# Four gather sums of a graph network: arrivals and free places counted two gathers at a time

### Which function is being tuned?

```python
# layer 2 (twice: h = x @ W1, then x @ W2), with self loops
norm = dinv[src] * w * dinv[dst]
out = jax.ops.segment_sum(h[src] * norm[:, None], dst, num_segments=n_nodes)
...
# layer 3
msg = x[row] * edge_weight[:, None]
x_neigh = jax.ops.segment_sum(msg, col, num_segments=n_nodes)
...
# layer 4
messages = support[src] * edge_vals[:, None]
output = jax.ops.segment_sum(messages, dst, num_segments=input.shape[0])
...
x = _layernorm(x + layer(x, ...), axis=-1)      # four times
```

### What does the change do?

SyncE takes the gathers in pairs. Two neighbouring gathers raise one semaphore between them, and SyncE waits for both landings (32 instead of 16) and raises `arrived` by 2. Places are freed by 2, once the later of the two places is summed, and this wait now stands ahead of the wait for the landings. The table of eight numbers is still read, but only four of them are put through the maximum with 1.

```diff
--- before.py
+++ after.py
@@ -1518,7 +1518,7 @@
         hot = s.sb("hot", [P, RING, P])
         blank = s.sb("blank", [1, F])
         part = s.ctx.enter_context(nc.psum_tensor(f"{name}_part", [P, BANKS, F], FP))
-        gathered = [s.sem(f"gathered{n}") for n in range(BT)]
+        gathered = [s.sem(f"gathered{n}") for n in range(BT // 2)]
         arrived, freed = s.sem("arrived"), s.sem("freed")
         hot_ready, summed = s.sem("hot_ready"), s.sem("summed")
         blank_made, blanked, opened_first, opened, evicted = (
@@ -1540,18 +1540,19 @@
                     records.load(sp)
                 for to, of in fetch:
                     sp.dma_start(to, of).then_inc(fetched, 16)
-                held = [sp.alloc_register(f"{s.name}_done{n}") for n in range(BT)]
+                held = [sp.alloc_register(f"{s.name}_done{n}") for n in range(BT // 2)]
                 sp.sem_inc(freed, BT - LAG)
-                for e in range(EC):
+                for e in range(0, EC, 2):
                     n = e % BT
                     if n == 0:
                         done = at_least_one(sp, held, registers(nc, mybir.EngineType.SP, pairs, T_DONE, e, 1,
-                                                                TILES + 2 * BT))
-                    sp.wait_ge(gathered[n], (e // BT + 1) * 16)
-                    sp.sem_inc(arrived, 1)
-
-                    sp.wait_ge(summed, done[n])
-                    sp.sem_inc(freed, 1)
+                                                                TILES + 2 * BT)[1::2])
+
+                    sp.wait_ge(summed, done[n // 2])
+                    sp.sem_inc(freed, 2)
+
+                    sp.wait_ge(gathered[n // 2], (e // BT + 1) * 32)
+                    sp.sem_inc(arrived, 2)
                 if fetch:
                     sp.wait_ge(fetched, 16 * len(fetch))
 
@@ -1564,7 +1565,7 @@
 
                     pool.wait_ge(freed, e + 1)
                     pool.indirect_dma_start(rows[:, e % BT, :], None, table,
-                                            bass.IndirectOffsetOnAxis(other[:, e, R_ROW:R_ROW + 1], 0)).then_inc(gathered[e % BT], 16)
+                                            bass.IndirectOffsetOnAxis(other[:, e, R_ROW:R_ROW + 1], 0)).then_inc(gathered[e % BT // 2], 16)
 
             @block.scalar
             def _(act):
```

### What does the profiler show before the change?

One profiled execution on the slowest core, in us unless ns is written; L12 is line 12 of the kernel. 1 busy time (PEld: TensorE's weight loads), 2 busy tenths in 40 slices (PEclk: granted clock), 3 DMA queues, 4 the chain that ended last, 5 costly groups with the idle time before them and its releaser, 6 DMA issues. The chain is left out here.

```text
span 4045.2 us, 50465 instructions
## 1 busy us (share of the span) xinstructions
PE 2955.0 (73%) x11557; PEld 1524.4 (38%) x11558; DVE 1759.4 (43%) x4351; ACT 935.2 (23%) x2456; POOL 2835.9 (70%) x3191
## 2 busy tenths in 40 slices
PE   7567666267888755767675788876999989488884
PEld 7444444145555333444432222332333334122221
DVE  8556565467888762222221222264222235122223
ACT  3111111167877641000020000032000014000002
POOL 5677677657777766777766777766777767577773
PEclk8777777589999877666787999987999999699997
DMA  3212110166776253333336777752777751277775
GB/s 114 84 51 69 53 60 26 33 214 202 205 200 200 66 137 92 105 105 106 105 106 183 209 211 207 208 117 80 207 209 205 208 171 66 84 210 209 208 209 171
DMA packets 220081, 576.90 MB, mean 143 GB/s; under 512 B 63335, under 2 KB 67439, under 8 KB 219437
## 3 DMA queue, kind: packets, MB, share of 16 engines
q0 software_dynamic: 170144, 465.11, 40.0%
q1 hardware_dynamic: 49714, 109.17, 8.5%
HBM read 527.32 MB, written 46.77 MB: 142 GB/s over the span
## 5 line engine op out<-in xcount | busy, mean ns | idle before, releaser
L1653 PE MATMUL g_part<-g_rows,g_hot 128*128 x3328 | 1524.6, 596 | 382.7 <-SPq L1551 177.9
L1653 PEld LDWEIGHTS g_part<-g_rows,g_hot 128*128 128x128 f32 x3328 | 650.4, 211 | 1256.2 <-issue 1223.1
L1611 DVE TENSOR_SCALAR g_hot<-k_columns,k_rec 128x128 f32<-128x128 f32 x1248 | 353.6, 362 | 808.3 <-PE g_part L1653 808.3
L675 POOL DMA_INDIRECT edges_by_dst<-fr_records,f_dst_slots x392 | 382.5, 976 | 167.6 <-issue 166.1
L1224 POOL DMA_INDIRECT at_rows<-h_table,k_rec x392 | 387.7, 989 | 152.7 <-issue 80.5
L1595 ACT COPY k_acc<-g_part 128x512 f32<-128x512 f32 (+1 forms) x100 | 53.2, 532 | 1874.8 <-PE g_part L1653 1874.8
L1566 POOL DMA_INDIRECT g_rows<-x_w_neigh,k_rec x392 | 372.4, 950 | 140.6 <-SPq L1554 65.4
L1566 POOL DMA_INDIRECT g_rows<-support,rs_rec_src x392 | 371.6, 948 | 139.7 <-SPq L1554 80.1
L1566 POOL DMA_INDIRECT g_rows<-hidden_scaled_w,k_rec x392 | 371.9, 949 | 138.1 <-SPq L1554 65.9
L1566 POOL DMA_INDIRECT g_rows<-x_scaled_w,k_rec x392 | 371.8, 948 | 132.1 <-issue 127.3
L1270 PE MATMUL at_part<-at_rows,at_hot 128*128 x832 | 363.3, 518 | 109.6 <-ACT at_rows L1247 64.6
(11 more groups left out here) (416 smaller groups left out, 3512.3 us busy)
## 6 DMA issues: line engine op xcount, KB each, us to landing
f_rows<-low_rows SPq DMA_DIRECT2D x28, 896.0 KB
f_x_in<-in_x SPq DMA_DIRECT2D x25, 256.0 KB, 2.7
h_table<-f_h SPq DMA_DIRECT2D x25, 256.0 KB, 2.1
gat_h_all<-h_table SPq DMA_DIRECT2D x5, 1280.0 KB, 18.7
n_x<-in_x SPq DMA_DIRECT2D x25, 256.0 KB, 3.7
x<-n_out SPq DMA_DIRECT2D x25, 256.0 KB
hidden_scaled_w<-k_acc SPq DMA_DIRECT2D x25, 256.0 KB
n_x<-x SPq DMA_DIRECT2D x25, 256.0 KB
```

Of the source, the lines that this page charges most:

```text
L675: pool.indirect_dma_start(by_dst, bass.IndirectOffsetOnAxis(dst_slots[:, j:j + 1], 0), records[:, j, :], None).then_inc(sem, 16)
L1611: dve.tensor_scalar(hot[:, j % RING, :], k.columns[:, 0:P], rec[:, j, R_LOCAL:R_LOCAL + 1], rec[:, j, R_W:R_W + 1], ALU.is_equal, ALU.mult ...
L1653: pe.matmul(part[:, bass.ds(tile[n] % BANKS, 1), 0:width].rearrange("p o f -> p (o f)"), hot[:, j % RING, :], rows[:, bass.ds(place[n], 1) ...
```

### What were the times without the change?

| | |
|---|---|
| time, median of 3 runs | 4047.53 us (4045.86 to 4048.68) |
| profiled execution, its time | 4047.06 us |
| profiled execution, its span | 4045.2 us |
| mean granted TensorE clock | 0.869 of full speed |
| PE busy | 2955.0 us (73%) |
| POOL (GpSimd) busy | 2835.9 us (70%) |
| DVE (VectorE) busy | 1759.4 us (43%) |
| ACT (ScalarE) busy | 935.2 us (23%) |
| first and last gather of g1 | issued at 1566.3 and 2058.3 us |
| first and last gather of g2 | issued at 2152.0 and 2647.4 us |
| first and last gather of g3 | issued at 2815.4 and 3315.9 us |
| first and last gather of g4 | issued at 3490.7 and 3994.0 us |

### What was expected?

The prediction took GpSimd's gather issue, 1.25 us a gather, to bound the four sums. Landing waits -12, places in g2 and g4 +8 and g3 +25 gave +21 us: 4068 us, between 4034 and 4090 us.

### What happened to the run time?

Change in run time: +0.58%.

The change makes the kernel slower: 4070.97 us median against 4047.12 us of the kernel before in the same comparison, a ratio of 1.0058 with a 95% interval of 1.0047 to 1.0069, that is 19 to 28 us. Each median is of eight runs.

The account below looks back on a forecast made before the run.

Parts of the forecast that it names:

- two of its terms: In the four sums: 12 us gained from later landing waits, and 4 us lost in each of g2 and g4.
- What bounds the sums: In the four sums GpSimd sets the pace: 0.95 us a gather plus 0.30 us; fewer SyncE instructions bring nothing in themselves.
- The loss in g3: In g3, TensorE's 3.60 us away from the sum at each of 25 blocks adds 1.0 us a block: 25 us.
- The loss in g2 and g4: Where a tile pair spans two pairs of gathers, places come late: 4 us lost in g2 and in g4.
- The chain: Place wait at spanning tile pairs: 2.5 + 3.7 + 1.0 + 1.4 us is 8.6 us, just the 8.75 there are.
- the 1.4 us for signals: Estimated signal time within the 8.6 us wait for a place, where a tile pair spans two pairs of gathers.
- The gain: In the four sums, gathers wait for landings five or six back: 1.5 us off each start, as much later, 12 us.
- The sum: Whole kernel: -12 + 8 + 25 = +21 us, 4068 us.
- The two wrong terms: The -12 us from later landing waits in the four sums and the +8 us from places in g2 and g4.
- The large term: The 25 us lost in g3, 1.0 us at each of 25 blocks where TensorE leaves the sum.
- The way to the other side: Only the landing wait was short, not places: some 6 us a sum gone in g2 to g4, about 4030 us; faster: 0.22.

### Why was the prediction right, and where two of its terms were not?

**Main cause.** In g3 TensorE leaves the sum for 3.6 us, 25 times, to multiply the nodes' own rows. Counting two gathers at a time takes away the slack with which the places bridged that pause. The sum then stretches from 500.5 to 526.1 us, while the whole kernel becomes 19 to 28 us slower. Cutting the pause into four pieces of about 1 us, with the same work, brings the changed kernel's g3 back to 498.7 us and the kernel to 4040.49 us (0.9989 of the kernel before in the same series, 0.9979 to 0.9998). Taking the product out takes 29.2 us from g3 in the changed kernel and 3.5 us in the kernel before.

**What bounds the sums: right.** The forecast took GpSimd's 0.95 us for a gather and the 0.30 us behind it as the pace. In every sum of both kernels 391 steps of 1.25 us are 489 us, and nearly all of the rest is idle time beyond the 0.30 us. The 1764 instructions fewer (50465 before, 48701 after), which lie on SyncE, bring nothing to be seen: a kernel with only the order of the two waits changed keeps all 50465 and took 4037.72 us.

**The loss in g3: right in mechanism and size.** The forecast was 1.0 us for each of 25 blocks, 25 us; g3 lost 25.6. The mechanism was worked out, the 1.0 us was an estimate: the stalls run from 0.1 to 2.8 us, so that the size came out this close is in part luck. A place is freed seven issues ahead instead of eight, and a landing is told up to 1.25 us later. Both halves were shown: with the places freed one by one again g3 took 507.4 us, with the landings told one by one 513.3 us, with both 500.5 us (and the kernels 4046.24, 4054.37 and 4037.72 us). The place is the larger half, 12.8 us alone against 6.9. Neither is the whole, and in these single profiles they cost 5.9 us more together than the sum of the two. That would fit a shared slack, which the first half partly uses up; it was not tested.

**The loss in g2 and g4: wrong step.** The forecast had a place wait 8.6 us of the 8.75 there are when a pair of tiles spans two pairs of gathers, and took 4 us lost in each. No such loss is seen: g2 fell from 495.4 to 492.2 us and g4 from 503.3 to 501.6. Against the kernel with only the order changed, which takes the gain out of the comparison, the pairs made -1.0 us in g2 (493.2 to 492.2) and +0.7 in g4 (500.9 to 501.6). After its first 20 us g2 shows no stall at all, though ahead of 40 of its gathers the profile names SyncE's release as what ended the usual 0.30 us. The chain fitted the room by the forecast's own sum, so the 4 us had no term behind them, and one of its terms looks too large, the 1.4 us for signals. In g3 the last PSUM bank is opened at 2812.85 + 2.15 = 2815.00 us, and the fifth gather, which waits for that, starts at 2815.35:

```profile
2812.85 2.15 ACT L1577 ACTIVATE g_part<-k_ones 128x512 f32<-128x512 f32 x4 [34.78 <-PE g_part L1623]
2815.35 0.94 POOL L1567 DMA_INDIRECT g_rows<-x_w_neigh,k_rec  x1 [4.72 <-SPq L1552]
```

In these 0.35 us the signal goes from ScalarE over TensorE's and SyncE's waits to GpSimd; in g4 and in the kernel before it is 0.35 to 0.36 us too. With 0.35 us for each of the chain's two ways over SyncE the chain would be 7.9 us (an estimate), well inside the 8.75. How long a landing takes to reach TensorE by way of SyncE was not measured, nor how many tile pairs span two pairs of gathers.

**The gain: too large.** The forecast took 12 us off, half of it at the starts, because a gather no longer waits for a landing four back. At the starts the idle time beyond 0.30 us in the first 20 us went from 2.0 to 2.2 us in g1, 2.9 to 2.2 in g2, 5.0 to 6.2 in g3 and 9.7 to 9.5 in g4: nothing in all. In g3 and g4 most of it was never a wait for a landing. There the fifth gather waits until TensorE has blanked the PSUM banks and ScalarE has opened them, before the change in g3 and g4:

```profile
2825.15 0.94 POOL L1566 DMA_INDIRECT g_rows<-x_w_neigh,k_rec  x1 [4.73 <-SPq L1554]
3505.22 0.94 POOL L1566 DMA_INDIRECT g_rows<-support,rs_rec_src  x1 [9.72 <-SPq L1554]
```

and after it for 4.72 and 9.84 us. In g2 the landings did count: before the change the fifth gather waited 2.08 us for a landing and the eighth 1.43 us.

```profile
2158.85 0.94 POOL L1566 DMA_INDIRECT g_rows<-hidden_scaled_w,k_rec  x1 [2.08 <-SPq L1554]
...
2163.72 0.95 POOL L1566 DMA_INDIRECT g_rows<-hidden_scaled_w,k_rec  x1 [1.43 <-SPq L1554]
```

After it GpSimd goes through to the seventh:

```profile
2152.69 0.95 POOL L1567 DMA_INDIRECT g_rows<-hidden_scaled_w,k_rec  x1 [0.30 <-issue]
2154.56 0.95 POOL L1567 DMA_INDIRECT g_rows<-hidden_scaled_w,k_rec  x1 [0.92 <-SPq L1552]
2155.81 0.94 POOL L1567 DMA_INDIRECT g_rows<-hidden_scaled_w,k_rec  x1 [0.30 <-issue]
2158.64 0.95 POOL L1567 DMA_INDIRECT g_rows<-hidden_scaled_w,k_rec  x1 [1.89 <-SPq L1552]
```

The seventh waits for the first pair of landings, since its place has not been used yet; TensorE starts to sum on the same signal, at 2154.58 us. The ninth waits for a place, because that sum has only begun. So most of what is gained at the landing is given back at the place. The first gathers of g2 land late: before the change they took 5.8 to 7.5 us where 3.7 is usual, and in either kernel the DMA engines were then fully busy (a busy share of 1.05, 395 GB/s), about half of it with loads from another queue. That those loads delay the gathers was not tested. What was gained lies mostly after the starts and is 5.7 us over g1, g2 and g4. Most of it comes with the order alone, without any pairs: a kernel with only that gained 4.9 us in these three sums and took 4037.72 us, a ratio of 0.9981 (0.9971 to 0.9990).

**The sum.** Forecast -12 + 8 + 25 = +21 us; the profiles show -5.7 in three sums and +25.6 in g3, +19.9. By the medians the change cost 23.9 us. The two wrong terms, -12 and +8, were to make -4 us together and made -5.7: one was too favourable, the other too unfavourable, and they nearly cancelled, which was luck. The large term carried the sum.

**The way to the other side.** The forecast named it: the places are not short, only the wait for the landing was. That held after the start of g1, g2 and g4, and not in g3. What sets g3 apart is TensorE's side job. The load of the stretch shows it where the average over the whole profile (73%) does not. The stretch from 2830 to 3310 us lies within g3 in both kernels (us, then the busy time of PE, PEld, DVE, ACT, POOL; PEclk; DMA share; GB/s); first the kernel before:

```profile
2830.00:3310.00 480.00, 449.50 (x1011) 185.85 (x1009) 126.14 (x425) 26.06 (x44) 359.22 (x379) 1.00 0.71 207
```

and the changed kernel:

```profile
2830.00:3310.00 480.00, 429.16 (x954) 173.76 (x953) 123.51 (x408) 24.89 (x42) 342.41 (x362) 1.00 0.68 198
```

The granted clock is 1.00 in both, so the clock has no part in the loss of g3. TensorE was busy 94% of this stretch (449.5 us), and is less so after the change (429.2 us), because it waits for gathers that were not issued, and GpSimd issued 362 instead of 379 in the 480 us.

The gather instruction's 0.95 us is not the transfer: the data lands 3.7 us after the issue. The Trainium skill says so in "Perfetto Trace Analysis", section "DMA Instruction — SWDGE (GPSIMD)": the profiler's end is the end of descriptor generation and not of the data's movement. This trace agrees, with 0.95 us against 3.7 us. The time that a place is taken has to be worked out with the second number.

### What carries over to other kernels?

Before signals are counted in batches, work out how many issues ahead each place comes free, and compare what is left with the longest pause of the consumer, not with its average load. Here a batch of two on a ring of eight cost one issue (1.25 us) of slack at the place and up to one at the arrival. Where the consumer has a long side job, cut the job into short pieces first; with 1 us instead of 3.6 us the same pairs did no harm here. Fewer instructions on an engine that only passes signals on brought nothing here, where another engine's issue set the pace. And before a wait at the start of a loop is put down to one cause, look at what else must have happened by then: in g3 and g4 it was the opening of the PSUM banks and not a landing.

### What did the runs show of the hardware that was not expected?

The wait order on SyncE matters by itself: with the place waited for ahead of the landing, one gather at a time, the kernel was 0.2% faster (0.9981, 0.9971 to 0.9990). The own product (four matmuls, eight overlapping rows in the profile, 3.60 us in all) takes 25 x 3.6 = 90 us of TensorE's time but cost the kernel before only 3.5 us of its g3: the ring of eight places hid such a pause almost wholly, until 1.25 to 2.5 us of slack were taken from it. Signals were quick: from the end of ScalarE's last opening of a PSUM bank, over a wait of TensorE and one of SyncE, to the start of GpSimd's next gather it took 0.35 us.
